# Graph attention layer on one core: the set-up of W, h and the row terms rebuilt with new lists

## What was changed

W is loaded ahead of x's later batches. The scale of W comes from the largest sum of absolute values (ScalarE sums each row of W, Abs with an accumulator, and the two rows that a partition holds are added) instead of its largest element (VectorE); a gets a scale of its own. W times a is made by VectorE from W and a copy of a on every partition, and no longer by transposes and matmuls; the product with h is made of f16 halves. W's high half is written by ScalarE instead of GpSimd. The transposed h is split straight from PSUM, ScalarE writing its high and VectorE its low half; there is no f32 copy. The lists of TensorE, ScalarE and VectorE for the set-up are new: seven products of h and W stand ahead of the row products instead of two, VectorE writes W's low half ahead of h's, and in tiles 0 and 1 some pieces change places.

```diff
...
+        prod = e[:, 2:4, :].rearrange("p h n -> p (h n)").rearrange("p (c d) -> p c d", d=D)
+        a_sb = rows16[:, 0].rearrange("p x n -> p (x n)").bitcast(F32).rearrange("p (h s d) -> p h s d", h=HEADS, s=2)
+        hT16_places = [rows16[:, h].rearrange("p x n -> p (x n)").rearrange("p (b x k j) -> p b x k j", b=2, x=2, k=KC)
+                       for h in (1, 2)]
+        w_scale = scales[:, 0:1]
+        a_scale = scales[:, 1:2]
...
             for tiles in (slice(0, 1), slice(1, LB)):
                 sp.dma_start(x_sb[:, tiles, :], x_t[:, tiles, :]).then_inc(x_batch_in[0] if tiles.start else x_first_in, 16)
-            sp.dma_start(a_rows[:, :], a.rearrange("h (q d) o -> (h q) (d o)", d=P)).then_inc(a_in, 16)
+            for f in range(KC):
+                sp.dma_start(w_sb[:, f, :], W_k[:, f, :]).then_inc(w_in[f], 16)
             for k in range(1, BATCHES):
-                if k == BATCHES - 1:
-                    for f in range(KC):
-                        sp.dma_start(w_sb[:, f, :], W_k[:, f, :]).then_inc(w_in[f], 16)
                 sp.dma_start(x_sb[:, LB * k:LB * (k + 1), :], x_t[:, LB * k:LB * (k + 1), :]).then_inc(
                     x_batch_in[k], 16)
+            sp.dma_start(a_sb.rearrange("p h s d -> p (h s d)"), a.rearrange("h d o -> o (h d)").to_broadcast(
+                [P, HEADS * 2 * D])).then_inc(a_in, 16)
             load_adj(0)
...
-            pool.wait_ge(scale_step, 4)
-            nc.gpsimd.tensor_scalar(w16[:, 0], w_sb, w_scale[:, 0:1], None, ALU.mult).then_inc(w_hi_ready, 1)
 
         @block.tensor
         def _(pe):
...
+            def spread_sizes():
+                pe.wait_ge(size_ready, KC + 1)
+                for f in range(KC):
+                    pe.matmul(size_ps[:, 0, :], size[:, f:f + 1].to_broadcast([P, P]), ident[:, :],
+                              start=(f == 0), stop=(f == KC - 1))
+                pe.matmul(size_ps[:, 1, :], size[:, KC:KC + 1].to_broadcast([P, P]), ident[:, :],
+                          start=True, stop=True).then_inc(size_spread, 1)
 
             def transpose_h(k):
                 pe.wait_ge(h_ready, k + 1)
-                wait(pe, hT_ready, k)
+                if k == 1:
+                    pe.wait_ge(scale_step, 1)
+                wait(pe, hT_split, k - 1)
                 for f in range(KC):
                     for b in range(LB):
-                        last = pe.transpose(hT_ps[:, f, b * P:(b + 1) * P], h_sb[:, LB * k + b, f * P:(f + 1) * P],
-                                            ident[:, :])
+                        last = pe.transpose(hT_ps[k % 2][:, f, b * P:(b + 1) * P],
+                                            h_sb[:, LB * k + b, f * P:(f + 1) * P], ident[:, :])
                 last.then_inc(hT_in_psum, 1)
 
             def rows_product(k):
-                pe.wait_ge(hT_ready, k + 1)
-                pe.wait_ge(wa_ready, 1)
-                wait(pe, rows_ready, k - 1)
-                for f in range(KC):
-                    last = pe.matmul(rows_ps[k % 2], wa[:, f, :], hT[:, f, COLS * k:COLS * (k + 1)],
-                                     start=(f == 0), stop=(f == KC - 1))
+                pe.wait_ge(hT_split, BATCHES - 1 if k < 2 else BATCHES)
+                pe.wait_ge(wa_split, 1)
+                passes = [(f, y, z) for y, z in ((0, 0), (1, 0), (0, 1)) for f in range(KC)]
+                for n, (f, y, z) in enumerate(passes):
+                    last = pe.matmul(rows_ps[k], wa16[:, z, f, :], hT16(k, y)[:, f, :],
+                                     start=(n == 0), stop=(n == len(passes) - 1))
                 last.then_inc(rows_in_psum, 1)
...
-                wait(pe, lo_of_group, t - 1)
-                for y, z in ((0, 0), (1, 0), (0, 1)):
-                    if y == 0 and z == 0:
+                for y, z in parts:
+                    if y == z == 0:
+                        wait(pe, lo_of_group, t - 1)
                         pe.wait_ge(hT_hi_ready, batch + 1)
...
+            whole = ((0, 0), (1, 0), (0, 1))
+
             pe.wait_ge(ident_ready, 1)
-            stay_busy(44)
-            transpose_w(0)
-            transpose_w(1)
-            transpose_a()
+            stay_busy(50)
+            spread_sizes()
             transpose_h(0)
-            pe.wait_ge(w_max_ready, 1)
-            pe.matmul(w_max_ps, w_max[:, :].to_broadcast([P, P]), ident[:, :], start=True,
-                      stop=True).then_inc(w_max_spread, 1)
-            pe.wait_ge(scale_step, 1)
-            stay_busy(10)
-            w_times_a()
-            transpose_h(1)
-            h_times_w(0)
+            stay_busy(16)
+            for part in whole:
+                h_times_w(0, (part,))
+                h_times_w(1, (part,))
+                if part == (1, 0):
+                    transpose_h(1)
+            for t in range(2, 5):
+                h_times_w(t, whole)
             transpose_h(2)
-            rows_product(0)
-            rows_product(1)
+            h_times_w(5, whole)
+            h_times_w(6, whole)
             transpose_h(3)
-            h_times_w(1)
-            rows_product(2)
-            rows_product(3)
-            h_times_w(2)
+            for k in range(BATCHES):
+                rows_product(k)
+            h_times_w(7, whole)
+            h_times_w(8, whole)
             transpose_src()
-            for t in range(3, TILES):
-                h_times_w(t)
-            for t in range(TILES):
+            for t in range(9, TILES):
+                h_times_w(t, whole)
+            weighted_sum(0, 0)
+            weighted_sum(0, 1)
+            transpose_head(0)
+            weighted_sum(0, 2)
+            weighted_sum(0, 3)
+            for t in range(1, TILES):
...
+            def add_up_w(f):
+
+                act.wait_ge(w_in[f], 16)
+                nc.scalar.activation(prod[:, LB * f:LB * (f + 1), :].rearrange("p c d -> p (c d)"), w_sb[:, f, :], ACT.Abs,
+                                     accum_out=size[:, f:f + 1]).then_inc(size_ready, 1)
+
+            def add_up_a():
+                act.wait_ge(a_part_in, 16)
+                nc.scalar.activation(a_size[:, :], a_part[:, :], ACT.Abs,
+                                     accum_out=size[:, KC:KC + 1]).then_inc(size_ready, 1)
+
+            def hi_w():
+                act.wait_ge(scale_step, 4)
+                nc.scalar.activation(w16[:, 0], w_sb, ACT.Copy, scale=w_scale).then_inc(w_hi_ready, 1)
+
+            def hi_hT(k):
                 act.wait_ge(hT_in_psum, k + 1)
-                nc.scalar.copy(hT[:, :, COLS * k:COLS * (k + 1)],
-                               hT_ps).then_inc(hT_ready, 1)
+                nc.scalar.copy(hT16(k, 0), hT_ps[k % 2]).then_inc(hT_hi_ready, 1)
 
             def copy_rows(k):
                 act.wait_ge(rows_in_psum, k + 1)
-                nc.scalar.mul(rows[:, COLS * k:COLS * (k + 1)], rows_ps[k % 2], 1.0 / H_SCALE).then_inc(rows_ready, 1)
...
-                    if h == 2:
-                        act.wait_ge(hT_split, BATCHES)
...
+                if t == 0 and h == 2:
+                    act.wait_ge(group_in_tp, TILES)
                 nc.scalar.activation(rows16[:, h, 0], e[:, h, :], ACT.Copy, scale=W_SCALE).then_inc(hi_of_rows[h], 1)
 
+            act.dma_start(a_part[:, :], a.rearrange("h d o -> (h d o)").rearrange("(p q) -> p q", p=P)).then_inc(
+                a_part_in, 16)
+            add_up_a()
             root(0)
+            add_up_w(0)
+            add_up_w(1)
+            normalise(0)
             root(1)
-            normalise(0)
+            hi_w()
+            hi_hT(0)
+            normalise(1)
+            hi_ht(0)
             root(2)
-            copy_wT(0)
-            normalise(1)
+            hi_hT(1)
             root(3)
-            copy_wT(1)
-            copy_aT()
-            copy_hT(0)
-            copy_wa()
+            hi_ht(1)
+            hi_ht(2)
             normalise(2)
-            copy_hT(1)
+            hi_ht(3)
+            hi_ht(4)
             normalise(3)
-            hi_ht(0)
-            copy_hT(2)
+            hi_ht(5)
+            hi_hT(2)
+            hi_hT(3)
             copy_rows(0)
             copy_rows(1)
-            copy_hT(3)
-            hi_ht(1)
+            hi_ht(6)
             copy_rows(2)
             copy_rows(3)
+            hi_ht(7)
             act.wait_ge(std_ready, BATCHES)
             nc.scalar.activation(warm[:, :], std[:, 0:1], ACT.Exp)
-            hi_ht(2)
-            hi_ht(3)
+            hi_ht(8)
             leaky(0, 0)
-            hi_ht(4)
+            hi_ht(9)
             leaky(0, 1)
-            hi_ht(5)
             exp(0, 0)
-            hi_ht(6)
+            hi_ht(10)
+            hi_rows(0, 0)
+            hi_ht(11)
             leaky(0, 2)
-            hi_ht(7)
-            hi_rows(0, 0)
-            hi_ht(8)
+            hi_ht(12)
             exp(0, 1)
-            hi_ht(9)
+            hi_ht(13)
+            hi_rows(0, 1)
+            exp(0, 2)
+            hi_ht(14)
```

(174 more changed lines are left out.)

4 lines of the change are left out of this document (removed).

## The program it belongs to

```python
h = jnp.maximum(_layernorm(x, axis=-1), 0.0)          # x: 2048 x 256 f32
ht = (h @ W).reshape(N, 4, 256).transpose(1, 0, 2)    # W: 256 x 1024
src = jnp.einsum('hnd,hd->hn', ht, a[:, :256, 0])     # a: 4 x 512 x 1
dst = jnp.einsum('hnd,hd->hn', ht, a[:, 256:, 0])
e = jax.nn.leaky_relu(src[:, :, None] + dst[:, None, :], 0.01) + adj[None]   # adj: 2048 x 2048
att = jax.nn.softmax(e, axis=-1)
out = x + jnp.einsum('hij,hjd->hid', att, ht).mean(axis=0)
```

## Baseline

| what | us |
|---|---|
| time, median of three runs | 458.36 (457.49 to 460.07) |
| the profiled execution's own time | 459.91 |
| its span | 458.1 |
| TensorE matmuls busy (96% of the span) | 440.0 |
| VectorE busy (83%) | 382.5 |
| ScalarE busy (82%) | 377.2 |
| line 437, leaky, 128x2048, one | 1.991 |
| line 445, exp, 128x2048, one | 1.991 |
| line 459, high half of rows, 128x2048, one | 1.910 |
| line 423, high half of ht, 128x1024, one | 1.020 |
| line 585, low half of ht on VectorE, one | 1.222 |

### Its profile

One profiled execution on the slowest core, in us unless ns is written; L12 is line 12 of the kernel. 1 busy time (PEld: TensorE's weight loads), 2 busy tenths in 40 slices (PEclk: granted clock), 3 DMA queues, 4 the chain that ended last, 5 costly groups with the idle time before them and its releaser, 6 DMA issues.

```text
span 458.1 us, 8623 instructions
## 1 busy us (share of the span) xinstructions
PE 440.0 (96%) x3689; PEld 370.2 (81%) x3689; DVE 382.5 (83%) x404; ACT 377.2 (82%) x308; POOL 6.1 (1%) x7
## 2 busy tenths in 40 slices
PE   6589989999999999999999999999999999999997
PEld 4474433398989898989898989898989898989896
DVE  4843588769999999989898989898989898989720
ACT  1345599689999999898989898989898989898610
POOL 0400000000000000000000000000000000000000
PEclk9858999999999999999999999999999999999999
DMA  8200344499999999989999999998999999998910
GB/s 279 112 1 1 162 207 92 93 214 206 224 183 231 179 238 192 225 167 224 173 229 175 226 161 225 157 240 177 229 152 216 170 245 174 218 164 137 162 47 12
DMA packets 209686, 79.25 MB, mean 173 GB/s; under 512 B 200656, under 2 KB 206816, under 8 KB 207088
## 3 DMA queue, kind: packets, MB, share of 16 engines
q1 hardware_dynamic: 209648, 78.70, 81.5%
HBM read 26.22 MB, written 2.13 MB: 62 GB/s over the span
## 4 chain that ended last, share of the span: by engine, by line
PE 90%; DVE 4%; ACT 2%; DMA 2%; issue 1%; SPq 1%
PE f_ps L341 73%; PE tp L320 6%; PE tp L309 6%; DMA e<-in_L_gnn_W_dram 2%; PE f_ps L285 2%; PE f_ps L267 2%; DVE e L609 2%; ACT e L437 1%; PE f_ps L276 1%; DVE ht L585 1%; DVE var_eps L547 1%; PE tp L253 1%; DVE rows L628 0%; DVE stats L542 0%; ACT ht L423 0%
## 5 line engine op out<-in xcount | busy, mean ns | idle before, releaser
L341 PE MATMUL f_ps<-ht,wt 128*128 128x256 f16 x3072 | 338.1, 273 | 0.0
L341 PEld LDWEIGHTS f_ps<-ht,wt 128*128 128x128 f16 x3072 | 300.6, 98 | 34.8
L609 DVE CUSTOM_DVE_ANT_0 e<-e,adj_sb 128x2048 f32<-128x2048 f32 x64 | 146.2, 2284 | 7.3 <-DMA adj_sb<-in_adj_dram 3.6
L445 ACT ACTIVATE e<-e,neg_max 128x2048 f32<-128x2048 f32 x64 | 127.4, 1991 | 1.4 <-DVE neg_max L609 1.4
L437 ACT ACTIVATE e<-dst_rows,src_col 128x2048 f32<-128x2048 f32 x64 | 127.5, 1991 | 0.4 <-DMA dst_rows<-dst_dram 0.4
L628 DVE SCALAR_TENSOR_TENSOR rows<-e,rows 128x2048 f16<-128x2048 f32 x48 | 110.0, 2291 | 17.5 <-ACT rows L459 16.9
L459 ACT ACTIVATE rows<-e 128x2048 f16<-128x2048 f32 x33 | 63.0, 1910 | 0.9
L453 ACT ACTIVATE wt<-tp 128x1024 f16<-128x1024 f32 x32 | 30.9, 1017 | 22.7 <-PE tp L320 22.7
L616 DVE SCALAR_TENSOR_TENSOR wt<-tp,wt 128x1024 f16<-128x1024 f32 x32 | 37.6, 1217 | 6.1 <-ACT wt L453 6.1
L648 DVE SCALAR_TENSOR_TENSOR x_out<-f_ps,row_inv,x_out 128x256 f32<-128x256 f32 x64 | 30.6, 478 | 11.9 <-PE f_ps L341 11.8
L320 PE MATMUL tp<-ident,e 128*128 128x128 f32 x256 | 30.6, 273 | 0.0
(11 more groups left out here) (54 smaller groups left out, 120.5 us busy)
## 6 DMA issues: line engine op xcount, KB each, us to landing
adj_sb<-in_adj_dram SPq DMA_DIRECT2D x16, 1024.0 KB, 5.9
dst_rows<-dst_dram SPq DMA_DIRECT2D x4, 1024.0 KB, 9.3
x_out<-in_x_dram SPq DMA_DIRECT2D x16, 128.0 KB, 2.8
out_dram<-x_out SPq DMA_DIRECT2D x16, 128.0 KB, 2.5
wt<-in_x_dram SPq DMA_DIRECT2D x3, 512.0 KB, 6.5
wt<-rows SPq DMA_TRANSPOSE x96, 4.6
e<-in_L_gnn_W_dram SPq DMA_DIRECT2D x2, 512.0 KB, 7.7
wt<-in_x_dram SPq DMA_DIRECT2D x1, 384.0 KB, 3.7
```

The lines of the kernel that those rows point to most:

```text
L341: last = pe.matmul(f_ps[:, h, 0:D], weights(t, h)[:, w_part, c, :], ht[:, ht_part, c, h * D:(h + 1) * D], start=(c == 0 and w_part == ht_p ...
L445: nc.scalar.activation(e[:, h, :], e[:, h, :], ACT.Exp, bias=neg_max[:, h:h + 1], scale=-1.0, accum_out=row_sum[:, t % 2, h:h + 1]).then_i ...
L609: nc.vector.tensor_tensor_reduce(e[:, h, :], e[:, h, :], adj_sb[:, t % 2, :], -1.0, FLT_MAX, ALU.add, ALU.min, neg_max[:, h:h + 1]).then_i ...
```

## Timing with the edit

Change in run time: -3.0%.

The changed kernel took 444.75 us, median of four runs (444.49 to 446.01), beside 459.02 us (457.49 to 460.07) for the kernel before: a ratio of 0.9697 (0.9661 to 0.9733), about 14 us less. The profiled span fell from 458.1 to 442.9 us, 15.2 us. I had forecast 7 us less, and 446.5 us as the lower end of the range.

The account below looks back on a forecast made before the run. The start of the first weighted sum, behind the set-up and a nearly full ScalarE, was taken as the bound: 5.1 plus 1.3 plus 0.6 us, 7 us saved, gives 451.4 us, range 446.5 to 456.5 us.

Parts of the forecast that it names:

- That the loop is unchanged: From about 92 us on: TensorE's back-to-back weighted sums, 21.1 us a tile with 16 transposes beside them, stay as they are.
- That the gain is what the first weighted sum starts earlier: Whole kernel: the change counts by how much earlier the first weighted sum starts, from 91.9 us to near 85 us.
- W's high half, GpSimd to ScalarE: Set-up: W's high half takes 1.9 us instead of GpSimd's 5.4 us, helping allow a first product near 17 us.
- 7 us by estimate: Set-up: VectorE takes over W times a in sixteen pieces amounting to two 2048-wide passes of 2.3 us; 7 us estimated.
- That VectorE, not TensorE, would pace the seven products: Ahead of the row products: VectorE, with W times a at an estimated 7 us, sets the pace of the seven products.
- The clock: Strongest counter-case: granted clock 0.66 or lower through seven products, 4.5 us each; row copies some 8 us later, about 461 us.
- The first leaky near 55.5 us, 1.3 us earlier than before: End of the set-up: first leaky near 55.5 us instead of 56.8 us, row copies done near 49 us instead of 50.
- The first product: Set-up: with W landing near 9 us, the first product of h and W near 17 us instead of 33.2 us.
- The stalls there (about 4 us) stay: From the first leaky to the first weighted sum: ScalarE's stalls, about 4 us, remain after the change.
- the five high halves of ht that left the stretch behind the first leaky: Behind the first leaky: six high halves ahead of the last one instead of eleven, 5.1 us of ScalarE less.
- 0.6 us for the order: A term of the 7 us sum: 0.6 us saved by the order.

## Review

### Why the prediction had the direction and missed the size

**The main cause.** The products of h and W start 17.5 us earlier (15.78 instead of 33.24 us), and that pays for putting seven of them, not two, ahead of the row products. The placement is worth nothing without the earlier start: with the placement and tile 0's order alone the kernel took 462.7 us beside 459.5 us (ratio 1.0059), its first leaky 10.5 us later and the stretch behind it 10.5 us shorter. In the changed kernel the leaky did not come later but 4.7 us earlier, and the stretch behind it shrank by the same 10.6 us, 35.3 to 24.75 us: 15.3 us of span. The earlier start with only two products ahead of the row products was not run, so what the placement adds to it is not shown.

Between the kernel with the placement alone and the changed one the leaky moves by 15.25 us (67.28 to 52.03 us). By the two traces TensorE begins 7.9 us earlier (the matmuls of W times a at 23.71 us in the one, the first product at 15.78 us in the other). From there to the row products takes 24.1 us instead of 29.8 us, 5.7 us less: TensorE is busy 8.1 us less (29.6 to 21.55 us), W times a being gone and the granted clock 1.00 instead of 0.83, and idle 2.4 us more. And from the row products to the leaky it takes 12.2 instead of 13.75 us, 1.6 us less.

**That the loop is unchanged: right.** 27.75 us from the last high half of ht to tile 1's transposes in both kernels, 22.71 us a tile behind. **That the gain is what the first weighted sum starts earlier: not so.** That start moved by 18.5 us, and with the placement alone by 3.1 us (to 88.77 us) with nothing gained; the last high half moved by 15.3 us, as the span did.

**W's high half, GpSimd to ScalarE: right.** I counted 1.9 us in place of 5.4 us. With that part alone put back on GpSimd the kernel took 450.3 us, 3.9 us above the changed one, which the noise does not tell from 3.5 us; on the way stood two things that I had not counted. The operation on GpSimd ran 5.45 us, two VectorE operations on 128x4 elements beside it took 3.50 and 1.70 us where 0.16 to 0.17 us is their length elsewhere, and TensorE, having waited 4 us, ran the first product at a granted clock of 0.50. In the kernel before the same thing reached further: a VectorE operation of 0.17 us took 3.8 us, ended with GpSimd's pass at 23.3 us, and held ScalarE's square root, the copy of W transposed behind it, and so TensorE until 24.7 us. The Trainium skill, "SBUF — State Buffer", section "SBUF: two separate sides", has VectorE and GpSimd share a port pair under an exclusive lock, VectorE operations with two SBUF inputs or in a two-port mode among those that block. The traces agree that such operations can stall while GpSimd runs (one that began 0.01 us after GpSimd's pass kept its 0.18 us); the one of 3.50 us, though, ended at 16.53 us with GpSimd's pass running until 18.25 us, which differs from a lock held for the whole instruction. GpSimd's spans are the roughest in such a trace, but as far as it goes the measurement decides.

**W times a: right that it left TensorE's path, oversized on VectorE.** I gave VectorE 7 us by estimate; its sixteen pieces took 0.35 us each, start to start, 5.6 us in all. On TensorE the 32 small matmuls took 7.0 us, because the granted clock was 0.50 there; at 1.00 they took 3.7 us. With two standing in for them, in the kernel with the placement alone, the first leaky came 4.0 us earlier and the time fell 6.6 us. That VectorE, not TensorE, would pace the seven products is not borne out for VectorE alone: from the first product to the row products TensorE was busy 21.55 of 24.1 us, and waited for VectorE 2.5 us of it; VectorE was busy 21.8 us.

**The clock: named only as a risk, and it was a gain.** I took a stay at 0.66 as the way to end slower, with the row copies some 8 us later; by the rows that I took it from, seven products of 4.55 us instead of 2.75 us are 12.6 us, and I did not say what takes up the rest. It was the kernel before that paid: TensorE idle from 18.5 to 24.6 us, then granted 0.50 (1.2 GHz of 2.4) to about 37 us. Keeping it busy with dummy matmuls in that gap made the kernel before 3.5 us faster, its leaky 3.9 us earlier. The changed kernel was granted 1.00 from 20 to 40 us. The Trainium skill, "TensorE: Matmul & The Clock Gate", section "The HAM clock gate", gives the two levels and has idleness lower the clock and activity raise it; the traces agree on both levels, and on the fall after the 6.2 us without matmuls; but with the dummies in place it fell to 0.50 again behind W times a, ahead of which TensorE had waited only 0.94 us. This gain overlaps with that of W times a, whose length it halved, so the two are not to be added.

**The first leaky near 55.5 us, 1.3 us earlier than before: the first step that failed, by 3.5 us.** It came at 52.0 us, 4.7 us earlier, the row copies being done at 45.9 instead of 49 us. The first product stood 1.2 us earlier than I had it, and W times a, which in my account paced the seven products with 7 us of VectorE, took 5.6 us and did not pace them alone. How the 3.5 us divide over these was not tried.

**"The stalls there (about 4 us) stay": the second step that failed, and the larger, by 4.9 us.** I priced the five high halves of ht that left the stretch behind the first leaky at their 1.0 us of ScalarE, 5.1 us in all, added 0.6 us for the order, and took ScalarE's idle time as fixed. The work was about right (29.8 to 24.5 us, 5.3 us less), but the idle time went as well: 5.5 us before (I had read it as about 4 us), 0.3 us after.

The stretch had not been ScalarE's alone. TensorE was busy 31.2 us of its 35.3 us with products of 2.76 us and waited the other 4.1 us for VectorE to empty the other half of `tp`; ScalarE waited 5.0 us, six times, for the products, 3.75 us of it in two waits where TensorE ran three of them without a gap. With five products fewer TensorE was busy 21.8 us, and ScalarE, busy 24.5 of 24.75 us, set the pace: it waited 0.3 us. With the same placement in the kernel before the stretch shrank the same way (24.85 us, 0.4 us of waits).

Two tiles put back behind the leaky cost 5 us (450.5 us) where their work on ScalarE is 1.8 us; 1.6 us of the rest is the clock, 0.50 behind a wait of TensorE. The old order of tile 0's large pieces, with the same seven high halves behind the leaky, left the waits at 1.0 us and the time 1.2 us higher (446.7 us), not clear of the noise. So 35.3 us fell to 24.75 us where my terms give 29.6 us.

Together 3.5 and 4.9 us are, but for rounding, the 8.2 us of span by which I was short (7.0 forecast, 15.2 measured).

**Not tried.** W's earlier place in the loading order (it landed at 11.8 us before, its second half at 8.3 us after) and the f16 row products (5.3 us of matmuls instead of 7.0 us) were not undone alone; their shares in the 7.9 and the 1.6 us are read from the traces only.

### What to carry to other kernels

When work is moved out of a stretch in which an engine has both work and waits, ask for each wait which piece it stands in front of: if that piece leaves, the wait can leave with it. Count the stretch for every engine, not only for the one that looks full: here five tiles fewer saved 2.1 us each, work and waits together, and not the 0.9 us of ScalarE, because TensorE with 2.76 us a product had set the pace. Moving work ahead of a deadline moves the deadline unless the work starts earlier as well; here the same placement without the earlier start was worth nothing. And a granted clock below 1 in the rows of the kernel before is a debt that a change may repay, to be put into the sum and not only into the risks.

### What the runs showed of the hardware

VectorE operations on 128x4 elements, 0.16 to 0.17 us long, took 3.50, 1.70 and 3.8 us while GpSimd ran a 5.4 us pass over 128x2048 f32 elements, while 128x256 statistics on VectorE beside the same pass kept their length (1.39 us for four). Matmuls of 128x2 outputs, though TensorE was busy with them without a gap for 3.7 us, were followed by a granted clock of 0.50; and in the kernel before the clock stayed at 0.50 through all 7.0 us of them. With the kernel unchanged its mean granted clock varied from one execution to the next (0.978 and a span of 459.7 us, 0.985 and 456.4 us); the changed kernel stayed between 0.996 and 0.999. That TensorE's gap in the set-up of the kernel before makes the difference is likely, but not shown. On ScalarE a table load of 1.28 us stood ahead of the first Abs and another ahead of the first square root, both hidden behind the first loads; the Abs operations behind the second load, at 6.37 and 8.33 us, needed none.
